# Reordering the start and the end of a state-space and expert kernel: warming, small products, decay sums, scores ahead, output products on VectorE

### What is the reference?

```python
xn = layernorm(x)
# state-space branch
p = (xn * rsqrt(mean(xn * xn) + 1e-6) * norm_w) @ in_proj_w.T
z, x_ssm, B, C, dt_raw = split(p, [256, 256, 128, 128, 4])
xc = silu(causal_conv(x_ssm, conv_w, width=4) + conv_b)
dt = softplus(dt_raw + dt_bias)
dA = exp(-exp(A_log) * dt)                     # per token and head (4 heads of 64)
h[t] = h[t-1] * dA[t] + (dt[t] * xc[t]) outer B[t]
y[t] = h[t] @ C[t] + D * xc[t]
s = xn + (y * silu(z)) @ out_proj_w.T
# expert branch
e = argmax(xn @ Wg + bg)                       # one of 8 experts per token
f = gelu(xn @ W1[e]) @ W2[e]                   # 128 -> 512 -> 128
out = x + s * silu(f)
```

### What was edited?

The warming loop has 9 rounds of 3 products instead of 5 rounds of 4. The first convolution products move behind the small products and the transposes of the key weights; the first gate pair comes behind both, and the decay sums move ahead of the third gate pair. ScalarE takes the exponential of softplus before the copy of wT, and the first convolution pieces before the gates. The decay logarithms are computed from the half of dt directly. The decayed scores are written into L in place of a buffer of their own; x_dt has six buffers and x_w four. Chunks 13 and 15 get their inputs and scores as a second chunk in steps 10 to 12, chunk 14 in step 11; GpSimd adds the outputs only in steps 10 and 11, behind its scatters. All four final groups are on VectorE.

```diff
--- before.py
+++ after.py
@@ -27,7 +27,7 @@
 GP = GT * P
 NJ = NT + E - 1
 HALF = NT // 2
-WARM = 5
+WARM = 9
 LN_EPS = 1e-5
 RMS_EPS = 1e-6
 
@@ -62,7 +62,12 @@
 RANK = NT * NSM
 
 OWN_BANK = 8
+
+AHEAD = [n + 2 for n in range(11)] + [14] + [None] * 4
+SECOND = {10: 13, 11: 15}
+
 POOL_FROM = 10
+POOL_SUMS = (10, 11)
 
 def mamba_moe(nc, x, w_in, w_out, w1, w2, consts, out):
     with ExitStack() as ctx:
@@ -154,9 +159,8 @@
         tok_hi = th_flat[:, NT * NJ:2 * NT * NJ].bitcast(BF16).rearrange("p (t a j) -> p t a j", t=NT, a=2)
         zs = sb("zs", [P, 2, T])
         vT = sb("vT", [P, T])
-        m = sb("m", [P, 2, NH, P])
-        x_dt = sb("x_dt", [P, 3, DI])
-        x_w = sb("x_w", [P, 2, DI])
+        x_dt = sb("x_dt", [P, 6, DI])
+        x_w = sb("x_w", [P, 4, DI])
         state = sb("state", [P, 2, DI])
         state_d = sb("state_d", [P, DI])
         yo = sb("yo", [P, 2, 2, P])
@@ -312,7 +316,7 @@
 
             pe.wait_ge(warm_zero, 1)
             with pe.Fori(0, WARM) as i:
-                keep_busy(4)
+                keep_busy(3)
 
             def transpose_group(g, b):
                 for t in range(g * GT, (g + 1) * GT):
@@ -337,7 +341,6 @@
             pe.wait_ge(w_scaled, 1)
             pe.wait_ge(xqT_done, 1)
             small_products(0)
-            conv_inputs(0, 0, 6)
             pe.wait_ge(xq_done, 2)
             pe.wait_ge(xqa_done, 6)
             transpose_group(1, 1)
@@ -353,11 +356,11 @@
             small_products(2)
             pe.wait_ge(xqT_done, 3)
             small_products(3).then_inc(small_ps, 1)
-            conv_inputs(0, 1, 7)
             pe.wait_ge(wz_scaled, 1)
             for h, at in enumerate((WB, WC)):
                 ins = tr(bank[3][:, h * P:(h + 1) * P], w_s[:, at:at + P], ident[:])
             ins.then_inc(wT_ps, 1)
+            conv_inputs(0, 0, 6)
 
             def gates(g):
                 for h in range(2):
@@ -368,17 +371,16 @@
             def read_keys(g):
                 mm(bank[2], w_bc[:], tokens_T(g * GP, GP), start=True, stop=True).then_inc(v_ps, 1)
 
-            gates(0)
             pe.wait_ge(wT_done, 1)
             mm(bank[3][:, 0:D], wT[:, 1, :], wT[:, 0, :], start=True, stop=True).then_inc(w_bc_ps, 1)
+            conv_inputs(0, 1, 7)
+            gates(0)
             pe.wait_ge(bf_ready, 2)
             pe.wait_ge(hot_done, 1)
             mm(bank[2][:, RANK:RANK + NT * E], before_bf[:], hot[:].rearrange("p t e -> p (t e)"), start=True, stop=True)
             mm(bank[2][:, RANK + NT * E:RANK + 2 * NT * E], ones_bf[:], hot[:].rearrange("p t e -> p (t e)"), start=True, stop=True)\
                 .then_inc(rank_ps, 1)
             gates(1)
-            pe.wait_ge(z_done, 1)
-            gates(2)
 
             pe.wait_ge(sums_ready, 3)
             pe.wait_ge(log_decay_done, 2)
@@ -386,10 +388,12 @@
             mm(bank[3][:, 0:P], decay[:].rearrange("p a k -> p (a k)"), upto[:], start=True, stop=True)
             mm(bank[3][:, P:P + NT * NH], after[:], decay[:, 0, :], start=True, stop=True)
             mm(bank[3][:, P + NT * NH:2 * P], ones[:], decay[:, 0, :], start=True, stop=True).then_inc(cum_ps, 1)
+            pe.wait_ge(z_done, 1)
+            gates(2)
+            pe.wait_ge(rank_used, 2)
+            read_keys(0)
             pe.wait_ge(z_done, 2)
             gates(3)
-            pe.wait_ge(rank_used, 2)
-            read_keys(0)
             pe.wait_ge(v_done, 1)
             read_keys(1)
 
@@ -451,7 +455,7 @@
                     pe.wait_ge(s_done, n - 2)
                 elif n:
                     pe.wait_ge(state_done, n)
-                mm(bank[5][:, 0:DI], xq[:, n, :], x_w[:, n % 2, :], start=True, stop=True).then_inc(s_ps, 1)
+                mm(bank[5][:, 0:DI], xq[:, n, :], x_w[:, n % 4, :], start=True, stop=True).then_inc(s_ps, 1)
 
             def chunk_output(n):
 
@@ -465,8 +469,8 @@
                            vT[:, n * P:(n + 1) * P], start=True, stop=True)
                 for h in range(NH):
                     half = h % 2 * HD
-                    ins = mm(bank[6][half:half + HD, h // 2 * P:(h // 2 + 1) * P], x_dt[:, n % 3, h * HD:(h + 1) * HD],
-                             m[:, n % 2, h, :], start=True, stop=True)
+                    ins = mm(bank[6][half:half + HD, h // 2 * P:(h // 2 + 1) * P], x_dt[:, n % 6, h * HD:(h + 1) * HD],
+                             L[:, n * NH + h, :], start=True, stop=True)
                 ins.then_inc(y_ps, 1)
 
             def project_out(n):
@@ -495,16 +499,20 @@
                     tile(js[0], lambda: chunk_output(n))
                 else:
                     chunk_output(n)
-                if n + 2 < NT:
-                    transpose_inputs(n + 2)
+                if AHEAD[n]:
+                    transpose_inputs(AHEAD[n])
+                if n - 1 in SECOND:
+                    scores(SECOND[n - 1])
                 if n + 1 < NT - 1:
                     chunk_state(n + 1)
                 if len(js) > 1:
                     tile(js[1], lambda: None)
-                if n + 2 < NT:
-                    scores(n + 2)
+                if AHEAD[n]:
+                    scores(AHEAD[n])
                 if n >= 1:
                     project_out(n - 1)
+                if n in SECOND:
+                    transpose_inputs(SECOND[n])
                 if n in X_AT:
                     c, h = X_AT[n]
                     pe.wait_ge(tap, 3 * (2 * c + h))
@@ -513,7 +521,7 @@
             pe.wait_ge(bf_ready, 5)
             pe.wait_ge(minus_in, 16)
             pe.wait_ge(z_done, 4)
-            keep_busy(5, 0)
+            keep_busy(3, 0)
             pe.wait_ge(pieces_in, 16 * 3)
             pe.wait_ge(pieces_r_in, 16 * 3)
             log_decays(0)
@@ -582,10 +590,10 @@
             tokens_to_sbuf(1, 1)
             tokens_to_sbuf(3, 5)
             a(neg_a[:], c("A_log"), ACT.Exp).then_inc(a_exp, 1)
+            act.wait_ge(abs_done, 1)
+            a(sm[:, 2, :], sm[:, 1, :], ACT.Exp, scale=-1.0).then_inc(e_done, 1)
             act.wait_ge(wT_ps, 1)
             a(wT[:].rearrange("p h d -> p (h d)"), bank[3][:, 0:2 * P], ACT.Copy).then_inc(wT_done, 1)
-            act.wait_ge(abs_done, 1)
-            a(sm[:, 2, :], sm[:, 1, :], ACT.Exp, scale=-1.0).then_inc(e_done, 1)
             act.wait_ge(w_bc_ps, 1)
             a(w_bc[:], bank[3][:, 0:D], ACT.Copy).then_inc(w_bc_done, 1)
 
@@ -604,14 +612,14 @@
                 act.wait_ge(v_ps, g + 1)
                 a(vT[:, g * GP:(g + 1) * GP], bank[2], ACT.Copy).then_inc(v_done, 1)
 
-            gates(0)
-            gates(1)
             act.wait_ge(small_const, 2)
             last_tap(0, 0)
             last_tap(0, 1)
+            gates(0)
+            gates(1)
             gates(2)
+            keys_to_sbuf(0)
             gates(3)
-            keys_to_sbuf(0)
             act.wait_ge(cum_ps, 1)
             act.wait_ge(cT_done, 2)
             a(sm[:, 9:11, :].rearrange("p a b -> p (a b)"), bank[3][:, P:2 * P], ACT.Exp).then_inc(cum_exp, 1)
@@ -627,10 +635,10 @@
                 if n == NT - 1:
                     return
                 act.wait_ge(xdt_done, n + 1)
-                if n >= 2:
-                    act.wait_ge(s_ps, n - 1)
+                if n >= 4:
+                    act.wait_ge(s_ps, n - 3)
                 for h in range(NH):
-                    ins = a(x_w[:, n % 2, h * HD:(h + 1) * HD], x_dt[:, n % 3, h * HD:(h + 1) * HD], ACT.Copy,
+                    ins = a(x_w[:, n % 4, h * HD:(h + 1) * HD], x_dt[:, n % 6, h * HD:(h + 1) * HD], ACT.Copy,
                             scale=sm[:, 9, n * NH + h:n * NH + h + 1])
                 ins.then_inc(xw_done, 1)
 
@@ -693,10 +701,12 @@
                     conv_tanh(1, 1)
                 if n - 2 in X_AT:
                     conv_tanh(*X_AT[n - 2])
+                if n - 1 in SECOND:
+                    inputs(SECOND[n - 1])
                 if len(js) > 1:
                     tile(js[1])
-                if n + 2 < NT:
-                    inputs(n + 2)
+                if AHEAD[n]:
+                    inputs(AHEAD[n])
                 if n in X_AT:
                     last_tap(*X_AT[n])
 
@@ -801,25 +811,15 @@
                 pool.wait_ge(y2_done, 2 * n + 2)
                 g.tensor_tensor(y1[:, n % 2, :, :], y1[:, n % 2, :, :], y2[:, n % 2, :, :], ALU.add).then_inc(sum_done, 1)
 
-            def finish(k):
-                at = group(k)
-                pool.wait_ge(gate_done, k + 1)
-                pool.wait_ge(s_done, at.stop)
-                g.tensor_tensor(xn[:, at, :], xn[:, at, :], f_all[:, at, :], ALU.mult).then_inc(u_done[k], 1)
-                pool.wait_ge(u_done[k], 1)
-                g.tensor_tensor(xn[:, at, :], xn[:, at, :], xs[:, at, :], ALU.add).then_inc(out_done[k], 1)
-
             for n in range(NT):
                 if POOL_FROM <= n and n + 1 < NT - 1:
                     decayed_state(n + 1)
-                if POOL_FROM <= n < NT - 1:
-                    add_outputs(n)
```

(34 more changed lines are left out.)

### What does the profiler show before the change?

One profiled execution on the slowest core, in us unless ns is written; L12 is line 12 of the kernel. 1 busy time (PEld: TensorE's weight loads), 2 busy tenths in 40 slices (PEclk: granted clock), 3 DMA queues, 4 the chain that ended last, 5 costly groups with the idle time before them and its releaser, 6 DMA issues.

```text
span 150.9 us, 2918 instructions
## 1 busy us (share of the span) xinstructions
PE 133.0 (88%) x915; PEld 100.2 (66%) x917; DVE 107.2 (71%) x315; ACT 79.9 (53%) x195; POOL 80.3 (53%) x105
## 2 busy tenths in 40 slices
PE   6969997899998999998999998999799999998230
PEld 2338653333235987888898887989699899886120
DVE  0786369899048968769478587659695765897992
ACT  3087339665899884555362554554544555366000
POOL 7977993402702063727374737473737346744930
PEclk9999789999999999999999999999999999999955
DMA  4904003457769876656464827283626630036134
GB/s 114 351 11 44 0 0 152 145 153 239 238 106 260 192 192 196 170 180 185 167 201 148 255 97 264 99 276 114 230 72 180 220 121 17 24 112 184 38 101 139
DMA packets 16455, 22.59 MB, mean 150 GB/s; under 512 B 2216, under 2 KB 8920, under 8 KB 16440
## 3 DMA queue, kind: packets, MB, share of 16 engines
q1 hardware_dynamic: 12488, 17.25, 37.9%
q0 software_dynamic: 1840, 4.12, 9.3%
q10 hardware_dynamic: 2112, 1.05, 2.4%
HBM read 18.47 MB, written 3.64 MB: 147 GB/s over the span
## 4 chain that ended last, share of the span: by engine, by line
PE 67%; DVE 13%; ACT 6%; issue 6%; DMA 3%; another core or an unknown queue 1%; POOL 0%; SPq 0%; DVEq 0%; POOLq 0%
PE bank L423 13%; PE pair_a L414 13%; PE bank L330 5%; PE bank L468 4%; PE pair_b L481 3%; PE pair_b L454 3%; DMA xs<-x 3%; PE pair_a L364 3%; PE bank L464 3%; PE bank L324 2%; PE bank L369 2%; PE pair_a L400 2%; PE pair_b L400 2%; PE pair_b L402 2%; DVE r_y L1084 2%
## 5 line engine op out<-in xcount | busy, mean ns | idle before, releaser
L786 POOL DMA_INDIRECT f_rows<-f_t,tok_out x23 | 23.3, 1012 | 31.9 <-ACT f_t L650 29.1
L781 POOL DMA_INDIRECT xg<-xn_rows,tok_in x23 | 23.0, 1001 | 18.9 <-DVE tok_out L1058 6.7
L414 PEld LDWEIGHTS pair_a<-xgT,w_t 128*128 128x128 f32 x184 | 22.8, 191 | 5.2 <-issue 3.8
L643 ACT ACTIVATE hT<-pair_a 128x512 f32<-128x512 f32 x23 | 13.7, 596 | 23.4 <-remote 11.5
L414 PE MATMUL pair_a<-xgT,w_t 128*128 128x128 f32 x184 | 24.9, 278 | 1.1 <-ACT xgT L639 1.0
L423 PE MATMUL bank<-w_t,hT 128*128 128x128 f32 x184 | 25.5, 282 | 0.0
L1043 DVE SCALAR_TENSOR_TENSOR cv<-bank,half_w,cv 128x384 f32<-128x384 f32 (+3 forms) x30 | 19.3, 643 | 6.5 <-ACT cv L600 4.3
L423 PEld LDWEIGHTS bank<-w_t,hT 128*128 128x128 f32 x184 | 22.3, 191 | 2.1 <-issue 2.1
L633 ACT ACTIVATE x_w<-x_dt,sm 128x64 f32<-128x64 f32 x60 | 15.9, 342 | 2.4 <-DVE x_dt L1065 2.4
L1072 DVE TENSOR_TENSOR m<-L,pair_b 128x512 f32<-128x512 f32 x15 | 10.3, 684 | 3.8 <-PE pair_b L443 3.7
L1079 DVE TENSOR_TENSOR r_y<-bank,ecum 128x256 f32<-128x256 f32 x15 | 6.3, 417 | 6.8 <-PE bank L468 6.8
(11 more groups left out here) (187 smaller groups left out, 259.0 us busy)
## 6 DMA issues: line engine op xcount, KB each, us to landing
w_t<-w SPq DMA_DIRECT2D x46, 256.0 KB
ecum<-ec_rows SPq DMA_DIRECT2D x2, 768.0 KB
xn_rows<-xn POOLq DMA_DIRECT2D x1, 1024.0 KB, 5.5
out<-xn SPq DMA_DIRECT2D x4, 256.0 KB, 2.2
xs<-x SPq DMA_DIRECT2D x2, 256.0 KB, 3.9
xs<-x ACTq DMA_DIRECT2D x2, 256.0 KB, 4.4
ecum<-ec_rows SPq DMA_DIRECT2D x2, 256.0 KB
L<-f_rows SPq DMA_DIRECT2D x2, 256.0 KB, 3.6
```

Source lines behind the costliest of these rows:

```text
L414: ins = mm(bank[j % 2][:, h * P:(h + 1) * P], w1_t[:, j % 4, h * P:(h + 1) * P], xgT[:, j % 3, :], start=True, stop=True)
L643: a(hT[:, j % 2, :, :], bank[j % 2].rearrange("p (h t) -> p h t", h=HC), ACT.Gelu_apprx_tanh)\
L781: g.indirect_dma_start(xg[:, j % 4, :], None, xn_rows, bass.IndirectOffsetOnAxis(tok_in[:, j:j + 1], 0))\
L786: g.indirect_dma_start(f_rows, bass.IndirectOffsetOnAxis(tok_out[:, j:j + 1], 0), f_t[:, j % 4, :], None)\
```

### What were the times without the change?

| | us |
|---|---|
| median of 3 runs (lowest to highest) | 153.54 (152.81 to 154.46) |
| profiled execution, time | 152.62 |
| profiled execution, span | 150.9 |
| TensorE matmul busy | 133.0 (88%) |
| VectorE busy | 107.2 (71%) |
| ScalarE busy | 79.9 (53%) |
| GpSimd busy | 80.3 (53%) |
| TensorE busy, of the 44 us from 86 to 130 | 42.60 |
| VectorE busy, of the 8 us from 130 to 138 | 7.99 |
| TensorE busy, of the 13 us from 138 to 151 | 3.61 |

### Faster or slower?

Run time went up by 0.87%.

The change made the kernel slightly slower: the ratio of its time to that of the kernel before is 1.0087, with a 95% interval of 1.0056 to 1.0117. The medians over all 42 runs of each kernel hardly differ, 154.5 us before and 154.55 us after: the ratio compares only the undisturbed runs, within 1.5% of the fastest of their kernel, which are 14 of 42 before and 30 of 42 after.

What follows compares the result with a forecast made beforehand. A TensorE, ScalarE and VectorE chain bounds the first 50 us, TensorE the loop to 130 us, then VectorE. 153.5 less 2.2 (start) and 0.8 (end) gives 150.5 us, range 148.0 to 153.2 us.

Steps and rivals of the forecast that it cites:

- the end was to gain 0.8 us net: Last steps: earlier scores and inputs and no GpSimd collision, less VectorE's extra output groups and a later wait, gain 0.8 us.
- the later wait for GpSimd's sum: Step 10: VectorE waits later for GpSimd's sum, a cost named without a size of its own.
- where TensorE still bounds: Steps 10 and 11: scores and inputs of chunks 13 to 15 move there, where TensorE was to set the pace.
- The collision with GpSimd: End: the last three multiplications lose it, 1.47 us against 0.42, about 1 us in each of three or four operations.
- two more output groups on VectorE: End: VectorE pays for the lost collision with two more groups, 2 x 1.4 us, ahead of the last one.
- The start: 2.2 us forecast: Before the loop: earlier convolution order and exponential, less longer warming, net 2.2 to 2.8 us earlier, 2.2 counted.
- The exponential's wait of 1.48 us: Start: issuing the exponential before the copy of wT removes VectorE's 1.48 us wait, which should reach the decay sums.
- The convolution product and the longer warming: Start: product behind second transposes brings small products 0.9 us earlier; seven more warming products delay first transposes some 0.4 us.
- The granted clock: Strongest adverse case: stays halved over convolution products and gates, some 2.5 us more TensorE time; with full output-group cost, about 155.6 us.

### Why was the prediction wrong?

- **The forecast was 150.5 us, about 3 us faster; measured was 0.87% slower.** The main cause is at the end. VectorE's product of chunk 10 with its gate waits 1.41 us for a sum that GpSimd now makes behind two scatters. With only that order put back, the stretch from chunk 10's first product to the last addition took 25.71 us instead of 26.91; it was 25.03 us before the change. That is 1.20 of the 1.88 us lost. The changed end behind the old start took 26.90 us, the old end behind the new start 24.91 us, so the loss belongs to the end.
- **The step that failed first: the end was to gain 0.8 us net.** The forecast named the later wait for GpSimd's sum but put no price on it. GpSimd's queue was there to be read: in the order written, the sum would stand behind scatters that wait for ScalarE's copies of the expert tiles, while its operands are ready some 4 us earlier (124.99 against 129.26 us). The forecast also left out that VectorE takes over the additions of chunks 12 to 14, 0.43 us each; no run put these back alone.
- **That scores and inputs move to steps "where TensorE still bounds" was wrong for step 11.** TensorE had only one expert tile left there, and after the wait VectorE ran almost without gaps while TensorE waited 0.76 and 0.68 us for it. With one chunk per step put back the end was 0.41 us shorter.
- **The collision with GpSimd was right in kind, and its balance was near zero.** The forecast had about 1 us saved in each of three or four products, and two more output groups on VectorE to pay. VectorE's products without GpSimd beside them took 0.42 us instead of up to 1.48 us. But the two output groups that moved took about 2.7 us of VectorE. With those two groups put back on GpSimd the end was 0.56 us shorter: 2.67 us gained after chunk 15, 2.12 us lost before it.
- **The start: 2.2 us forecast, 0.72 us measured, and by another path.** The forecast followed the exponential, the routing and the decay sums to the first decay matrix (ScalarE's exponential). The exponential's wait of 1.48 us went, and the routing's first result came 2.12 us earlier. VectorE then waited 1.44 us for two products that TensorE issues behind both convolution products and a gate pair. But that wait of 1.48 us was not on the chain that ended last: before the change this chain ran through ScalarE's pass over the fourth gate pair, its copy of the first keys, a key product and five warming products. The decay sums, now ahead of the third gate pair, pushed that pair from 24.40 to 25.33 us; a key product, now ahead of the fourth, helped to push the fourth from 26.83 to 27.96 us. ScalarE's pass over the fourth began at 29.88 us instead of 28.80, 1.08 us later. From there to the first decay matrix it took 3.29 us instead of 5.09, because the key copy and the key product no longer stood between and two warming products fewer did. The 1.80 us less the 1.08 us are the 0.72 us gained. This is read from the chains; no run changed the order of keys and warming products alone.
- **Once the gate pairs stood behind the decay sums, the routing did matter.** With the two products for the ranks put ahead of the gate pair, the wait of 1.44 us vanished and the decay sums came 0.91 us earlier, but the first decay matrix only 0.42 us, since the second gate pair and then a transfer (0.50 us) took its place.
- **The convolution product and the longer warming: the balance was right, the two sizes were not.** The forecast gave 0.9 us for taking the product off the way and charged 0.4 us for the warming, 0.5 us in all; the small products came 0.57 us earlier. The seven more warming products delayed the first transposes by only 0.15 us, and VectorE's normalising until 12.71 us limited the gain. The granted clock still fell to half for about 3 us behind the small products in this kernel's profile, as it had before the change.
- **What stays open** is whether the loop between the two marks, from the first decay matrix to chunk 10's first product, is longer with the change. The measured interval, 0.9 to 1.8 us slower, leaves little for it beside the 1.16 us of start and end. In single profiles the loop took 87.7 to 91.4 us, too scattered to tell. The time of the kernel with the sums put ahead of the scatters was not shown to be lower, since its four runs scatter by 2 us; what is shown is that the stretch is shorter.

### What carries over to other kernels?

When work moves between engines, read the queue it lands in: an addition placed behind operations that wait for something else inherits their wait, and the consumer pays for it although the operands were long ready. When one wait on a chain is removed, look up in each other engine's order what the chain needs next; here the 1.48 us taken from one wait came back as 1.44 us of another. Before a wait is priced, see whether it lies on the chain that ended last; this one did not. Compare a stretch between two marks of the trace, when run-to-run scatter elsewhere is larger than the effect.

### What did the runs show of the hardware?

- Of VectorE's operations beside GpSimd's output products only those with both inputs in SBUF took longer. With two output groups put back on GpSimd, the sums and gate products took 1.05 to 1.37 us instead of 0.42, while the operations that read a PSUM bank kept their 0.41 us. In the kernel before, VectorE's sum began at 141.98 us, just after GpSimd's 1.26 us product at 141.91 us, and ended at 143.46 us, 0.29 us after it. With the two groups put back, three such operations ended 0.27 to 0.28 us after GpSimd's; so they look held back until GpSimd's had ended, rather than slowed throughout. The Trainium skill, page "SBUF — State Buffer", section "Who interferes with whom", says that a VectorE instruction with two SBUF inputs contends with a GpSimd instruction that reads SBUF, and one with at most one SBUF input, outside the modes that use two ports, does not; these traces agree.
- The same start had a halved granted clock of TensorE (1.2 instead of 2.4 GHz) for about 3 us, from 16.5 to 17.2 us on, in four profiles, and the full clock throughout in one (that with two output groups put back on GpSimd, an edit that touches only the end). There the two convolution products took 1.02 us each instead of 1.92 and 1.64, and the first decay matrix began at 32.35 us instead of 33.17. So between these two profiles the drop goes with 0.8 us, and it does not come in every run.
- In the loop ScalarE stood idle for up to 2.6 us at a time, three to six times in a profile, with no event in the trace that released it. On the chain that ended last such waits make up 2.01 us before the change and 4.48 us after it (1.94 and 2.54 us). The four profiles with at most 2.43 us of them on that chain had loops of 87.7 to 89.7 us, the four with 4.48 us or more 90.5 to 91.4 us; what causes them is open.
